# A 16-head delta-rule layer with mixture of experts: new call orders, one softplus activation, an evenly cut Q projection

## The diff under test

Four things at once:

1. The softplus `ln(1 + exp(x))` was put together from Abs, Relu, Exp, Identity and Ln on ScalarE, one pass on VectorE (`f_low`) and two on GpSimd (`softplus_a`, `softplus_b`); it is now one ScalarE activation per half. TensorE calls that waited for the old pieces wait for the one activation or for the gate.

```diff
-            def f_start(n, s):
+            def f_s(n, s):
                 act.wait_ge(f_proj, half(n, s))
-                wait(act, f_sum, half(n - 1, s))
-                nc.scalar.activation(fsp[:, s, 1], A[0][:], ACT.Abs, bias=dtb[:, n:n + 1]).then_inc(f_abs, 1)
-                nc.scalar.activation(fsp[:, s, 0], A[0][:], ACT.Relu, bias=dtb[:, n:n + 1]).then_inc(f_relu, 1)
-
-            @of_head(0)
-            def f_e(n, s):
-                act.wait_ge(f_abs, half(n, s))
-                nc.scalar.activation(fsp[:, s, 1], fsp[:, s, 1], ACT.Exp, scale=-1.0).then_inc(f_exp, 1)
-
-            @of_head(0)
-            def f_w(n, s):
-                act.wait_ge(f_exp, half(n, s))
-                if s == L:
-                    act.wait_ge(gate_done, n + 1)
-                else:
-                    act.wait_ge(f_sub, half(n, L))
-                nc.scalar.activation(A[0][:], fsp[:, s, 1], ACT.Identity, bias=1.0).then_inc(f_w1, 1)
-
-            @of_head(0)
-            def f_l(n, s):
-                act.wait_ge(f_exp, half(n, s))
-
-                nc.scalar.activation(fsp[:, s, 2], fsp[:, s, 1], ACT.Ln, bias=1.0).then_inc(f_ln, 1)
+                wait(act, d_done, half(n - 1, s))
+                nc.scalar.activation(fsp[:, s], A[0][:], ACT.Softplus, bias=dtb[:, n:n + 1]).then_inc(f_soft, 1)
             @of_head(0)
             def f_d(n, s):
-                act.wait_ge(f_sum, half(n, s))
+                act.wait_ge(f_soft, half(n, s))
                 wait(act, lvl_upd[s], lev(n - 1, 0))
                 wait(act, blk_two[s], n)
...
-            def softplus_a(n, s):
...
-                nc.gpsimd.tensor_tensor(fsp[:, s, 3], fsp[:, s, 0], fsp[:, s, 3], ALU.subtract).then_inc(f_add, 1)
...
-            def softplus_b(n, s):
...
-                nc.gpsimd.tensor_tensor(fsp[:, s, 3], fsp[:, s, 3], fsp[:, s, 2], ALU.add).then_inc(f_sum, 1)
...
-            def f_low(n, s):
...
-                nc.vector.scalar_tensor_tensor(fsp[:, s, 3], A[0][:], 1.0, fsp[:, s, 1], ALU.subtract, ALU.subtract).then_inc(f_sub, 1)
```

```diff
+QHALF = TH // 2
...
-        xh, xl = (sb(n, [P, HALVES, KT, TH], FR) for n in ("xh", "xl"))
+        xh, xl = (sb(n, [P, KT, HALVES * TH], FR) for n in ("xh", "xl"))
...
-            def with_x(to, n, at, s, t=slice(None)):
+            def with_x(to, n, at, t):
                 pe.wait_ge(w_low, n + 1)
                 if n == 0:
-                    pe.wait_ge(s_xs, 2 * (s + 1))
+                    pe.wait_ge(s_xs, 2 * (1 + (t.stop > TH)))
                 cols = [slice(at + k * DK, at + (k + 1) * DK) for k in range(KT)]
-                return in_three(to, [((whh[:, n % 2, w], whl[:, n % 2, w]), (xh[:, s, k, t], xl[:, s, k, t]))
+                return in_three(to, [((whh[:, n % 2, w], whl[:, n % 2, w]), (xh[:, k, t], xl[:, k, t]))
                                      for k, w in enumerate(cols)])
             def with_xfg(n, at, part):
@@ -1594,24 +2018,28 @@
                     pe.wait_ge(conv_done, cv(n, x) - 1)
                 at = {"q": WQ, "k": WK, "v": WV}[CONVS[x]]
                 if x == CQ:
-                    with_x(qtail_ps, n, at, L, slice(TH - TAPS, TH))
+                    with_x(A[1][:, TH - QHALF:], n, at, slice(TH - TAPS, TH - TAPS + QHALF))
+                    with_x(A[2][:, 0:QHALF + TAPS], n, at, slice(TH - TAPS + QHALF, HALVES * TH)).then_inc(proj_done, 1)
                 else:
-                    with_x(A[1], n, at, L)
-                with_x(A[2], n, at, F).then_inc(proj_done, 1)
+                    with_x(A[1], n, at, slice(0, TH))
+                    with_x(A[2], n, at, slice(TH, HALVES * TH)).then_inc(proj_done, 1)
```

More of the change, by code:

```diff
@@ L428, in fetch_solved @@
                 sp.dma_start(TT[:, h % 2].rearrange("p s b n -> p (s b) n"), image(d_TT)).then_inc(tt_in, 16)
+            weights(1)
             zero_images()
[L431 to L442, removed]
+            send_low(0, L)
+            weights(2)
+            send_low(0, F)
+            send_nb(0)
+            fetch_blocks(0)
+            fetch_nb(0)
+            send_solved(0)
+            weights(3)
+            fetch_solved(0)
+            send_low(1, L)
+            send_nb(1)
+            send_low(1, F)
+            fetch_nb(1)
+            fetch_blocks(1)
+            for h in range(2, H - 2):
+                p = h - 1
+                send_solved(p)
+                fetch_solved(p)
+                if h > 2:
+                    out_weights(p)
+                send_low(h, L)
+                send_nb(h)
+                send_low(h, F)
+                weights(h + 2)
+                fetch_nb(h)
+                fetch_blocks(h)
+            send_solved(H - 3)
+            fetch_solved(H - 3)
+            send_low(H - 2, F)
+            send_nb(H - 2)
+            send_low(H - 2, L)
+            fetch_blocks(H - 2)
+            fetch_nb(H - 2)
+            send_solved(H - 2)
+            out_weights(H - 3)
+            fetch_solved(H - 2)
+            send_low(H - 1, L)
+            out_weights(H - 2)
+            send_nb(H - 1)
+            send_low(H - 1, F)
+            fetch_blocks(H - 1)
+            fetch_nb(H - 1)
+            send_solved(H - 1)
+            fetch_solved(H - 1)
+            out_weights(H - 1)
             sp.wait_ge(t_in, 16 * H)
@@ L619, in _ @@
             w_rest(0)
[L621 to L649, removed]
+            init(0, L)
@@ new lines, in _ @@
+            level(0, 0, L)
+            w_rest(1)
+            pair_blocks(1, 0, L)
+            level(1, 0, L)
+            init(0, F)
+            level(2, 0, L)
+            level(0, 0, F)
+            columns(0)
+            level(1, 0, F)
+            pair_blocks(1, 0, F)
+            pair_blocks(2, 0, L)
+            pair_blocks(3, 0, L)
+            pair_blocks(2, 0, F)
+            level(2, 0, F)
+            pair_blocks(4, 0, L)
+            level(3, 0, L)
+            pair_blocks(3, 0, F)
@@ new lines, in _ @@
+            init(1, F)
+            columns(1)
+            level(0, 1, F)
+            pair_blocks(1, 1, F)
+            level(2, 1, L)
+            level(1, 1, F)
+            pair_blocks(2, 1, L)
+            level(3, 1, L)
+            level(2, 1, F)
+            pair_blocks(2, 1, F)
+            pair_blocks(3, 1, F)
+            level(3, 1, F)
+            pair_blocks(4, 1, F)
+            pair_blocks(3, 1, L)
+            level(4, 1, L)
+            pair_blocks(4, 1, L)
+            pair_blocks(5, 1, L)
@@ new lines, in _ @@
+                init(n, L)
+                pair_blocks(1, n, L)
+                pair_blocks(2, n, L)
+                inv_rms(o)
+                level(5, h, F)
+            level(0, H - 2, L)
+            level(1, H - 2, L)
+            level(6, H - 3, F)
+            w_rest(H - 1)
+            init(H - 2, F)
+            level(2, H - 2, L)
+            pair_blocks(1, H - 2, F)
+            pair_blocks(2, H - 2, F)
+            pair_blocks(3, H - 2, F)
+            level(0, H - 2, F)
+            columns(H - 2)
@@ L904, in e_top @@
                 nc.scalar.copy(eh[e % SPLITS], we[e % SLOTS]).then_inc(e_high, 1)
-            for h in range(-1, H):
+            betas()
+            f_s(0, L)
+            tap(0, CK)
+            f_s(0, F)
+            gate(0)
+            f_d(0, L)
+            w_top(1)
+            silu(0, CK)
+            tap(0, CV)
+            init_kr(0, L)
+            f_d(0, F)
+            take_first(0)
+            silu(0, CV)
+            tap(0, CQ)
+            silu(0, CQ)
+            squares(0, KL)
@@ new lines, in _ @@
+            init_kr(0, F)
+            squares(0, KF)
+            squares(0, QF)
+            f_s(1, L)
+            copy_nbt(0)
+            tap(1, CK)
+            w_top(2)
+            f_s(1, F)
+            raise_blocks(0)
+            silu(1, CK)
+            f_d(1, L)
+            tap(1, CV)
+            init_kr(1, L)
+            copy_krt(0, L)
+            lower_t(0)
+            f_d(1, F)
+            gate(1)
+            take_first(1)
+            silu(1, CV)
+            tap(1, CQ)
@@ new lines, in _ @@
+            init_kr(1, F)
+            silu(1, CQ)
+            copy_x(4, 0, L)
+            squares(1, KL)
+            squares(1, KF)
+            copy_krt(0, F)
+            squares(1, QF)
+            copy_x(4, 0, F)
+            copy_x(5, 0, L)
+            copy_x(6, 0, L)
+            copy_x(5, 0, F)
+            copy_nbt(1)
+            copy_u(0, 0)
+            f_s(2, L)
+            tap(2, CK)
+            f_s(2, F)
+            copy_x(6, 0, F)
+            copy_u(0, 1)
+            f_d(2, L)
@@ L1025, in _ @@
             nc.vector.memset(eye[:, 0:SQ:BN + 1], 1.0).then_inc(s_nt, 1)
-            dve.wait_ge(s_const, 2)
             @of_head(0)
             def conv(n, x, back):
+                if n == 0 and x == CK and back == 1:
+                    dve.wait_ge(s_const, 2)
                 if back == 1:
@@ new lines, in _ @@
+            conv(0, CQ, 2)
+            conv(0, CQ, 3)
+            take_kk(1, 0, L)
```

(182 more changed lines are left out.)

912 lines of the change are left out of this document (649 added, 263 removed).

## What the kernel has to compute

```python
q, k, v = (silu(short_conv(x @ w)) for w in (q_w, k_w, v_w))       # 4 taps, 16 heads of 128
gk = -exp(A_log) * softplus(x @ f_w1 @ f_w2 + dt_bias)             # decay per channel
q, k, beta = l2norm(q) * Dk ** -0.5, l2norm(k), sigmoid(x @ b_w)
for t in range(T):                                                  # per head
    S = S * exp(g_t)
    S = S + b_t * outer(k_t, v_t - k_t @ S)
    o_t = q_t @ S
o = rms_norm(o) * o_norm_w * sigmoid(x @ g_w1 @ g_w2 + g_b2)
x = layernorm(x + o @ o_w)
p, idx = top_k(softmax(x @ Wr.T + bias), 2); w = p / (sum(p) + eps)
x = layernorm(x + sum_k w_k * expert[idx_k](x) + shared(x))
```

## Baseline

| | busy us of the 998.2 us span | share |
|---|---|---|
| TensorE matmul | 902.9 | 90% |
| TensorE weight load (overlaps) | 820.8 | 82% |
| VectorE | 686.3 | 69% |
| GpSimd | 695.7 | 70% |
| ScalarE | 561.5 | 56% |

### One profiled run, no edit

One profiled execution on the slowest core, in us unless ns is written; L12 is line 12 of the kernel. 1 busy time (PEld: TensorE's weight loads), 2 busy tenths in 40 slices (PEclk: granted clock), 3 DMA queues, 4 the chain that ended last, 5 costly groups with the idle time before them and its releaser, 6 DMA issues.

```text
span 998.2 us, 20296 instructions; the slowest of 8 cores (990.0 to 998.2 us)
## 1 busy us (share of the span) xinstructions
PE 902.9 (90%) x6816; PEld 820.8 (82%) x6816; DVE 686.3 (69%) x1579; ACT 561.5 (56%) x1239; POOL 695.7 (70%) x979
## 2 busy tenths in 40 slices
PE   4786989898989898989999999999999998987995
PEld 1666979897989898989898989898988987876884
DVE  4447675859595868586868586868685876334997
ACT  1755656657675767566667576757675651222331
POOL 4478786778787888787888788878887876121441
PEclk9787979899999999999999899999998999997998
DMA  4203030212121212112221222122212121510200
GB/s 112 64 12 78 17 82 12 56 30 56 44 57 43 55 46 56 44 52 49 52 48 52 49 52 49 52 49 52 49 52 49 31 49 31 181 48 1 79 17 21
DMA packets 112357, 50.48 MB, mean 51 GB/s; under 512 B 53248, under 2 KB 107648, under 8 KB 112256
## 3 DMA queue, kind: packets, MB, share of 16 engines
q1 hardware_dynamic: 112256, 49.20, 19.5%
HBM read 37.06 MB, written 12.12 MB: 49 GB/s over the span
## 4 chain that ended last, share of the span: by engine, by line
PE 74%; DVE 7%; issue 7%; ACT 4%; DMA 4%; POOL 3%; SPq 0%; POOLq 0%; DVEq 0%; ACTq 0%
PE a L1542 25%; PE ch L1542 11%; PE lvF L1542 11%; PE lvL L1542 8%; PE tiL L1542 7%; PE tiF L1542 7%; PE a L1628 2%; DMA scr_A<-NTK 1%; PE a L1649 1%; DMA blk<-scr_A 1%; DVE tiF L1191 1%; DMA R<-in_xT 1%; DVE tiF L1199 1%; DVE tiL L1203 1%; DVE bY L1194 1%
## 5 line engine op out<-in xcount | busy, mean ns | idle before, releaser
L603 POOL TENSOR_TENSOR NTK<-NTK,PB 128x256 f32<-128x256 f32 x192 | 125.9, 656 | 98.1 <-issue 85.9
L1040 DVE SCALAR_TENSOR_TENSOR pre<-a,const,pre 128x1023 f32<-128x1023 f32 (+1 forms) x144 | 157.8, 1096 | 21.8 <-ACT pre L740 21.0
L1542 PE MATMUL lvF<-FF,NTK 128*128 128x128 f32 (+3 forms) x896 | 129.0, 290 | 6.7 <-DVE AT L1105 2.9
L1542 PEld LDWEIGHTS lvF<-FF,NTK 128*128 128x128 f32 (+3 forms) x896 | 115.6, 187 | 10.8 <-issue 6.0
L1542 PE MATMUL lvL<-FL,NTK 128*128 128x64 f32 (+3 forms) x896 | 110.6, 269 | 6.7 <-ACT NTK L832 4.7
L877 ACT COPY U<-ch 128x128 f32<-128x128 f32 x128 | 34.2, 268 | 144.4 <-PE ch L1542 144.1
L1542 PEld LDWEIGHTS lvL<-FL,NTK 128*128 128x128 f32 (+3 forms) x896 | 105.8, 190 | 10.2 <-POOL FL L573 5.3
L606 POOL TENSOR_TENSOR FF<-FF,PB 128x512 f32<-128x512 f32 x96 | 107.8, 1123 | 0.0
L1542 PE MATMUL a<-xh,whh 128*128 128x512 f32 (+1 forms) x192 | 78.8, 410 | 1.7 <-DVE pre L1040 1.7
L1542 PE MATMUL ch<-U,KRt 128*128 128x128 f32 x224 | 53.6, 323 | 27.0 <-ACT U L877 27.0
L1542 PE MATMUL a<-xh,whl 128*128 128x512 f32 (+1 forms) x192 | 74.3, 387 | 0.0
(11 more groups left out here) (333 smaller groups left out, 2654.1 us busy)
## 6 DMA issues: line engine op xcount, KB each, us to landing
wh<-in_heads SPq DMA_DIRECT2D x16, 512.0 KB, 4.1
scr_A<-NTK SPq DMA_DIRECT2D x32, 256.0 KB, 2.3
TM<-scr_T SPq DMA_DIRECT2D x16, 512.0 KB, 4.2
TT<-scr_TT SPq DMA_DIRECT2D x16, 512.0 KB, 5.7
fsp<-in_experts SPq DMA_DIRECT2D x6, 384.0 KB, 3.6
ow<-in_o_w SPq DMA_DIRECT2D x16, 128.0 KB, 3.0
wh<-in_experts SPq DMA_DIRECT2D x3, 384.0 KB, 4.6
R<-in_xT SPq DMA_DIRECT2D x2, 512.0 KB, 7.8
```

What stands on the lines that cost most here:

```text
L603: nc.gpsimd.tensor_tensor(kl, kl, bcast(pl[:, :, 1:2], [P, C * HALF // n, n]), ALU.mult)
L1040: nc.vector.scalar_tensor_tensor(dst, src, w, dst, ALU.mult, ALU.add).then_inc(conv_done if back == HALO else conv_step, 1)
L1542: return nc.tensor.matmul(o, l, r, start=start, stop=stop)
```

## On the chip

Faster: a run takes 5.2% less time than it did.

The changed kernel takes 945.98 us (median of 4 runs, 940.94 to 949.62) against 997.98 us for the kernel before beside it. The ratio is 0.9475, with a 95% interval of 0.9432 to 0.9519: 52 us, where 30 were forecast. Medians given here include every run; the ratios leave the disturbed ones out, and differences between kernels are taken from ratios, a hundredth being 10 us.

The account below looks back on a forecast made before the run. The prediction took TensorE to bound the head loop, busy 102.43 of 108 us. Its terms, 10 + 14 + 5 + 1 = 30 us of 997, gave 967 us, between 948 and 986 us.

Parts of the forecast that it names:

- Q projection: Head loop: twelve even matmuls take 1.42 us, not 2.06; 0.64 us per head, 10 us over 16 heads, nearly all counting.
- TensorE's gaps and lost clock: Head loop: 5.6 us idle plus 1.7 us low clock in 108; new order closes about a third, 14 us over 720.
- The reason given for the gaps: Head loop: TensorE waits for ScalarE and VectorE copies queued behind long work; softplus takes about 5 us per head off ScalarE.
- slow matmuls can follow a gap: Head loop: TensorE loses 0.28 of 6 us, 1.7 us in 108, at the low clock.
- Start and end: First heads and last passes: 5 us back at the start, 1 us more from the written-out end.
- The reason for the start: Start: orders fitted to heads with no predecessor, and a softplus without its long chain, give back 5 us.
- The router: Router's new selection: replaces few short passes by about as many, so it brings nothing.

## Review

### Why the prediction was right in its sign and wrong in its size

The forecast was 967 us (948 to 986); measured are 946 us. Faster was right. The main cause of the outcome is the new order of the calls: with the one softplus and the even Q projection, but every call in its old place, the kernel took 994.79 us (ratio 0.9961), and the new order takes it to 945.98 us (0.9475), 49 of the 52 us. On the mean of the eight cores, in the profiled executions, the order took 24 us of TensorE's idle time (98.0 to 74.4) and 17 us of clock withheld (48.5 to 31.0).

- The step that failed: TensorE's gaps and lost clock were put at 7.3 of 108 us of the loop, and the change was to close a third of that over 720 us, 14 us (a third of 49 is 16). The order closed far more. Both factors were too small. The trace has 34.6 us of idle time and 26 us of withheld clock in the 660 us from 100 to 760, 61 us where 7.3 in 108 make 45; the stretch chosen had fewer dips of the clock than the loop has on the whole. And of the 61 us the change left 35, so it closed more than two fifths of them in that window alone, on the slowest cores; on the mean of the eight cores 58 us became 25.
- The reason given for the gaps was half right. TensorE did wait for copies of ScalarE and sums of VectorE, 32.7 us in that window. But the softplus was said to free the copies by taking 5 us per head off ScalarE. With the softplus (and the router) alone changed the kernel was 10 us slower (ratio 1.0103): the 29 waits for the copy of U stayed, 24.7 us, because the softplus did not stand between the copies in question (6.97 us apart, 6.98 before), and where it stood it brought 31 more table loads, 114 against 83. With them ScalarE was busy 37 us less, 2.3 us per head; the 77 us less of the whole change, 4.8 per head, came only with the order. The busy time of an engine off the critical path was taken for its delay to the critical one.
- What sets the gaps is the distance between links of the chunk chain in each list. Putting three links of TensorE's list next to each other again, with 20 matmuls moved out from between them, cost 12 us; putting one exp of ScalarE back between two copies of U, so that they stood 7.05 us apart and not 5.78, cost 17 us, with ScalarE's busy time unchanged at 484.1 us. The two were not run together; if they add they are 29 of the 49 us. The rest was not taken apart, but 7 us of it lie at the start, where the new order reaches the silu of head 0's Q at 46 us and not 53, and 7 us are what the written-out passes bring, together with 44 matmuls of unread result that stand in them. Some may be the 31 table loads, which the new order no longer has.
- That slow matmuls can follow a gap was in the forecast, but with 1.7 us in 108 where the loop on the whole has 26 in 660. With the one exp of ScalarE put back, a wait of 1.80 us for a late copy was followed by two groups of matmuls of 1.91 and 1.74 us that take 1.03 and 1.04 us when the wait is 0.70. In the kernel before, TensorE was busy 1.20, 1.33 and 0.96 us of three windows of 2 us, at a granted clock of 1.00, 1.00 and 0.95; in the next window, busy throughout, it had 0.50, the lower of its two levels, 1.2 and not 2.4 GHz. But not every gap costs that: with the three links put back next to each other TensorE was busy 1.51, 1.62 and 1.03 us of three such windows and kept a clock of 1.00, and that kernel's loss is idle time alone (13.1 us more on the mean of the cores, and 1.0 us more withheld), where the moved exp cost 11.1 us of idle time and 8.4 us of clock. What decides between the two was left open.
- Q projection, 10 us: right in its mechanism and per head (0.61 us in the timeline, 0.64 forecast). In the old order it was worth 14 us (there the clock withheld 8.5 us less as well, on the mean of the cores); in the new one some 5, where cutting it the old way again took the kernel to 953.39 us. That nearly all of it would count was wrong there: TensorE idles 5.8 us more with the shorter projection (mean of the cores). By the Trainium skill, "TensorE: Matmul & The Clock Gate", section "LDWEIGHTS (loading the stationary operand)", a weight load takes about P / 1.2 ns, an estimate of 107 ns for 128 columns; the trace agrees, as the 4-column matmuls before, each with weights of its own to load, start 0.11 us apart.
- Start and end, 5 and 1 us: 9.0 us at the start, 6.8 us behind the last projection, 2.0 us lost in the experts. The reason for the start was wrong: with one loop for all passes the first milestone comes at the same time, 46.1 us. The written-out end does count, with the matmuls of unread result in it: the stretch behind the last projection takes 85.9 us without them and 80.2 with them on the mean of the cores (93.1 and 80.7 on the slowest).
- The router was to bring nothing, and that fits: with the softplus and the router alone changed the experts' stretch took 97.8 us, and 98.2 before.

These are the windows of two us in the kernel before that the point on the gap rests on (behind the colon: length, busy time and count of TensorE's matmuls, its weight loads, VectorE, ScalarE and GpSimd, then TensorE's granted clock, the DMA share and GB/s):

```profile
444.00:446.00 2.00, 1.20 (x9) 0.91 (x7) 1.93 (x3) 2.00 (x4) 1.59 (x3) 1.00 0.00 0
446.00:448.00 2.00, 1.33 (x11) 1.33 (x12) 1.82 (x5) 1.24 (x3) 2.00 (x3) 1.00 0.01 4
448.00:450.00 2.00, 0.96 (x6) 0.58 (x5) 2.00 (x4) 1.16 (x4) 1.85 (x5) 0.95 0.32 34
450.00:452.00 2.00, 2.00 (x6) 1.64 (x7) 2.00 (x5) 1.98 (x2) 1.39 (x2) 0.50 0.29 32
```

### What to carry to other kernels

Where a serial chain passes through several engines beside a stream of independent work, look at the list of each engine between two links of the chain: on the engine that bounds the kernel there should be other work between them, and on the engines that help, little. One call in another place was worth 17 us here, while 37 us less work on ScalarE that did not stand between two links bought nothing, so shorten a helper's work only after asking where it stands. Price a gap of TensorE at its length, look whether the granted clock falls behind it, and do both over the whole loop and on all cores, not over one stretch of one core.

### What was not expected of the hardware

- With a shorter sequence on ScalarE, and the calls in their old order, the kernel was slower. One softplus (0.69 us) in place of five passes is not in the silu's table, and between silus it costs two loads of 1.28 us; that these loads make up the 10 us is not shown. The Trainium skill, "ScalarE: Activation LUTs", section "What ACT_TABLE_LOAD costs", adds a drain of about 1380 ns to each load of 1283 ns; this trace has the load and no drain of that size: the load at 465.27 us follows a copy that began at 464.99 and lasted 0.27, and the silu behind the load began at 466.57, by the rows of the kernel with the decay's exp moved back.
- The changed kernel's cores lay 11 to 18 us apart in its four executions, and those of the kernel before mostly 4 to 14 us; the slowest core of the changed kernel was another each time (4, 6, 0 and 2). Why some cores see more dips of the clock than others stayed open.
